# A gelu gate and a nine-way routed expert layer on one core: turned parameter rows, split scale chains, centred W2, and unit rows by a diagonal product

**Profiler page.** The page is one execution under the profiler, slowest core; times in us unless marked ns, Lnnn a source line. Parts: engine busy times, 40 slices in busy tenths (PEclk is TensorE's granted clock), DMA queues, the critical chain, the costliest instruction groups (busy, mean ns, idle before and its releaser), DMA issues.

```text
span 257.2 us, 4385 instructions
## 1 busy us (share of the span) xinstructions
PE 196.2 (76%) x1368; PEld 124.5 (48%) x1368; DVE 215.3 (84%) x563; ACT 137.8 (54%) x335; POOL 156.2 (61%) x174
## 2 busy tenths in 40 slices
PE   0215524998997977999699998799999799995520
PEld 0102211654564655666466675374667466564310
DVE  2634989579979896989899899999978999988755
ACT  0059922487857585793776366675954612503020
POOL 4322310267265433966966959559797794997932
PEclk9999999799999999999999999999999999998895
DMA  5897000040040040003001300130075013121022
GB/s 159 206 321 233 6 0 0 8 102 1 5 96 0 1 105 4 3 16 95 0 0 30 80 0 3 33 77 3 0 210 196 1 53 94 34 94 41 1 83 82
DMA packets 20955, 15.92 MB, mean 62 GB/s; under 512 B 6322, under 2 KB 20932, under 8 KB 20932
## 3 DMA queue, kind: packets, MB, share of 16 engines
q1 hardware_dynamic: 17360, 14.55, 20.3%
q10 hardware_dynamic: 3572, 1.08, 1.8%
HBM read 11.17 MB, written 4.46 MB: 61 GB/s over the span
## 4 chain that ended last, share of the span: by engine, by line
PE 36%; DVE 25%; DMA 11%; issue 9%; ACT 8%; ACTq 5%; SPq 3%; POOL 2%; DVEq 0%
PE hP L1182 11%; DMA mask<-onehots 8%; PE simP L1163 8%; ACTq L648 4%; DMA onehots<-ohT 3%; SPq L514 3%; PE yP L1224 3%; PE yP L1223 3%; PE yP L1222 3%; DVE smax L937 2%; DVE hm L1005 2%; DVE z L1021 2%; PE shortP L1198 2%; PE shortP L1139 2%; DVE out_sb L1057 2%
## 5 line engine op out<-in xcount | busy, mean ns | idle before, releaser
L1163 PE MATMUL simP<-uT 128*128 128x512 f16 (+3 forms) x288 | 56.8, 332 | 0.7 <-DVE smax L937 0.7
L606 POOL TENSOR_TENSOR hl<-hm,hh 128x512 f16<-128x512 f32 x32 | 39.1, 1222 | 25.5 <-ACT hh L744 25.5
L1182 PE MATMUL hP<-xmT,w1h 128*128 128x512 f16 x160 | 41.9, 385 | 5.8 <-issue 2.5
L1163 PEld LDWEIGHTS simP<-uT 128*128 128x128 f16 x288 | 25.9, 99 | 20.1 <-issue 2.9
L1224 PE MATMUL yP<-w2l,hh 128*128 128x256 f16 x128 | 35.5, 277 | 0.0
L1223 PE MATMUL yP<-w2h,hl 128*128 128x256 f16 x128 | 35.5, 277 | 0.0
L1222 PE MATMUL yP<-w2h,hh 128*128 128x256 f16 x128 | 35.5, 277 | 0.0
L749 ACT ACTIVATE z<-z,zb,zr 128x256 f32<-128x256 f32 x32 | 17.7, 593 | 25.2 <-DVE zb L1041 25.2
L595 POOL TENSOR_TENSOR xmT<-mixt,xmT 128x512 f16<-128x512 f32 x16 | 21.4, 1339 | 12.0 <-ACT xmT L715 11.8
L1131 PE MATMUL shortP<-ident,xn_st 128*128 128x128 f32 x64 | 14.0, 316 | 17.2 <-DVE xn_st L897 16.7
L937 DVE TENSOR_REDUCE smax<-simP 128x1 f32<-128x512 f32 (+3 forms) x48 | 26.1, 544 | 1.0 <-PE simP L1163 1.0
(11 more groups left out here) (156 smaller groups left out, 443.7 us busy)
## 6 DMA issues: line engine op xcount, KB each, us to landing
mask_sb<-onehots SPq DMA_DIRECT2D x16, 256.0 KB, 3.9
out<-out_sb SPq DMA_DIRECT2D x14, 256.0 KB, 2.2
x_sb<-in_L_attn_x SPq DMA_DIRECT2D x3, 1024.0 KB, 13.5
x_sb<-in_L_attn_x SPq DMA_DIRECT2D x4, 256.0 KB, 4.2
w1s<-in_L_ffn_W SPq DMA_DIRECT2D x2, 288.0 KB, 7.1
w2s<-in_L_ffn_W ACTq DMA_DIRECT2D x1, 512.0 KB
mask<-onehots SPq DMA_DIRECT2D x8, 64.0 KB, 3.8
tB<-onehots SPq DMA_DIRECT2D x16, 32.0 KB, 1.8
```

Of the source, the lines that this page charges most:

```text
L606: nc.gpsimd.tensor_tensor(hl[:, g, q - 1], hm[:, m % 4], hh[:, g, q - 1], ALU.subtract).then_inc(lo_done, 1)
L1163: last = mm(bank[:, 0:w], u[:, i * KD + k, t * P:(t + 1) * P], u[:, j * KD + k, lo * P:hi * P], start=(n == 0), stop=(n == len(terms) - 1))
L1182: last = mm(hP[H % 2][:, :], (w1h, w1l)[i][:, k, cols], xmT[:, b % 2, j * KD + k, g * GW:(g + 1) * GW], start=(n == 0), stop=(n == len(ter ...
```

**Timings so far.**

| what | before |
| --- | --- |
| time, median of 3 | 259.86 us |
| the profiled execution's own time, its span | 259.12 us, 257.2 us |
| busy: PE, DVE, ACT, POOL | 196.2, 215.3, 137.8, 156.2 us |
| PE busy in 0 to 18, 18 to 32, 32 to 42 us | 1.51, 7.84, 2.44 us |
| ACT busy in 18 to 32 us (14 us long) | 13.89 us |
| DVE busy in 32 to 42 us (10 us long) | 8.88 us |
| PE, DVE busy in 245 to 257.2 us | 0.70, 6.53 us |

**Reference program.**

```python
# x: (4, 1024, 256) float32; nine paths of 256 -> 64 -> 256
xn = (x - mean) / sqrt(var + 1e-5)                # by row of 256
# attention part
out = gelu(xn)
u = out / max(norm(out), 1e-12)                   # unit rows
ema_sim = u @ (ema / norm(ema))
sim = u @ u.T                                     # (1024, 1024) for each of 4 batches
seq_sim = max over earlier rows of sim            # row 0 takes ema_sim
novelty = exp(-tau * (w_seq * seq_sim + (1 - w_seq) * ema_sim))
attn = out * (1 - alpha + alpha * novelty)
# expert part
xm = k[0] * xn[t-1] + k[1] * xn[t] + k[2] * xn[t+1]
scores = tanh(xm @ Wo1 + bo1) @ Wo2 + bo2
e = argmax(scores)                                # one of 9 paths by row
y = (xm @ W1[e] + b1[e]) @ W2[e] + b2[e]
ffn = layernorm(xn + y) * gamma + beta
result = x + attn + ffn
```

**Modification.** The small parameters are loaded as 14 contiguous rows, turned by one transpose and kept as columns. W1 and W2 get a scale chain each, and the first loads come in another order. W2 and b2 get the mean of each row taken out, so that the rows of z, once the mean of xn (`zmean`) is added, have mean zero: ScalarE's `Square` with a running sum then gives their variance, in place of `bn_stats` and `bn_aggr`. The unit rows are turned and scaled at once: TensorE multiplies the gelu rows by a 128x128 diagonal of the reciprocal norms (made by ScalarE, for batch 0 by GpSimd). The last group goes row by row, with gamma and the row's scale on VectorE and beta added on GpSimd ahead of that. Batch 0 is normed in spans of 2, 3 and 3 tiles. The order tables are replaced by an explicit list of turns (`TURNS`) for every step.

```diff
-        unit_st = sb("unit_st", [P, 4, D])
+        unit_dg = sb("unit_dg", [P, 4, P])
...
+        spans = (slice(0, 2), slice(2, 5), slice(5, NT))
...
+        row_loads = [
+            (rows[0:6, :], mix_k.rearrange("j (k p) -> (j k) p", p=P)),
+            (rows[6:8, :], ema.rearrange("(k p) -> k p", p=P)),
+            (rows[8:12, :], b1[0:2 * NJ, :].rearrange("(j a) m -> j (a m)", a=2)),
+            (rows[12:13, 0:M], b1[E - 1:E, :]),
+            (rows[13:14, M:2 * M], bo1.rearrange("(o m) -> o m", o=1)),
+        ]
...
         # sync
             for i in range(NT // 2):
+                if i == NT // 2 - 1:
+                    for dst, src in w1_loads:
+                        sp.dma_start(dst, src).then_inc(w1_loaded, 16)
                 sp.dma_start(x_sb[:, 0, 2 * i:2 * i + 2], xv[0, :, 2 * i:2 * i + 2]).then_inc(x0_loaded[i], 16)
-            for dst, src in w1_loads:
-                sp.dma_start(dst, src).then_inc(w1_loaded, 16)
+            sp.dma_start(ema_row[:, :], ema.partition_broadcast(P)).then_inc(ema_loaded, 16)
+            for dst, src in router_loads:
+                sp.dma_start(dst, src).then_inc(router_loaded, 16)
...
         # gpsimd
+            def unit(n, t):
+                if n == 0:
...
+                    nc.gpsimd.tensor_scalar(unit_dg[:, t % 4], ident[:, :], rnorm[:, n % 2, t:t + 1], None,
+                                            ALU.mult).then_inc(unit0_ready, 1)
...
         # scalar: 14 loads are issued here in place of 20
-            for dst, src in small_loads:
-                act.dma_start(dst, src, allow_slow_non_contiguous=True).then_inc(small_loaded, 16)
             act.wait_ge(padded, 1)
+            for dst, src in row_loads:
+                act.dma_start(dst, src).then_inc(rows_loaded, 16)
+            for dst, src in knob_loads:
+                act.dma_start(dst, src).then_inc(knobs_loaded, 16)
             for dst, src in w2_loads:
-                act.dma_start(dst, src, allow_slow_non_contiguous=True).then_inc(w2_loaded, 16)
+                act.dma_start(dst, src).then_inc(w2_loaded, 16)
+            act.wait_ge(blank, 1)
+            nc.scalar.activation(junk[:, 0, 0:1], mhalf[:, 0:1], ACT.Gelu_apprx_tanh)
...
+            def w2_mean():
+                act.wait_ge(w2_loaded, 16 * len(w2_loads))
+                for j in range(NJ + 2):
+                    row = w2s[:, j, :] if j <= NJ else b2s[:, :]
...
+                    nc.scalar.activation(wide[:, j % 2], row, ACT.Copy, scale=-1.0 / D,
+                                         accum_out=nmean[:, j:j + 1]).then_inc(w2_means, 1)
...
             def unit(n, t):
+                if n == 0:
+                    return
...
-                nc.scalar.activation(unit_st[:, t % 4], out_sb[:, n, t], ACT.Copy,
+                nc.scalar.activation(unit_dg[:, t % 4], ident[:, :], ACT.Copy,
                                      scale=rnorm[:, n % 2, t:t + 1]).then_inc(unit_ready, 1)
...
+            def z_square(G, i):
...
+                nc.scalar.activation(wide[:, Y % 2], z[:, g, i], ACT.Square, bias=zmean[:, b, t:t + 1],
+                                     accum_out=zss[:, g, i:i + 1]).then_inc(zss_ready, 1)
...
         # vector
-            def w_max():
-
+            def w1_max():
+                dve.wait_ge(rows_kept, 1)
+                nc.vector.tensor_reduce(amax[:, 3:4], b1s, AX.X, ALU.max, apply_absolute_value=True)
                 dve.wait_ge(w1_loaded, 16 * len(w1_loads))
...
-            def z_stats(G, i):
-                dve.wait_ge(z_done, GT * G + i + 1)
-                need(dve, zmv_ready, G - 1)
-                nc.vector.bn_stats(zst[:, G % NG, i], z[:, G % NG, i]).then_inc(zst_ready, 1)
-
-            def z_var(G):
...
+            def z_var(G, i):
+                g, t = G % NG, z_span(G, i)
+                if not t:
+                    return
+                dve.wait_ge(zss_ready, GT * G + t.stop)
+                ts(zve[:, g, t], zss[:, g, t], 1.0 / D, sc[:, 13:14], ALU.mult, ALU.add).then_inc(zve_ready, 1)
...
+                if G == LAST_G:
...
+                    stt(xn_st[:, i], z[:, g, i], zmean[:, b, t:t + 1], gam[:, :], ALU.add,
+                        ALU.mult).then_inc(last_gamma, 1)
...
         # tensor
+            def rows_turn():
+                pe.wait_ge(rows_loaded, 16 * len(row_loads))
+                pe.wait_ge(consts, 1)
+                nc.tensor.transpose(yP[:, 0:14], rows[:, :], ident[0:14, 0:14]).then_inc(rows_turned, 1)
...
             def unit_turn(n, t):
...
                 for k in range(KD):
-                    last = nc.tensor.transpose(rows[:, k], unit_st[:, t % 4, k * P:(k + 1) * P], ident[:, :])
+                    last = mm(rows[:, k], out_sb[:, n, t, k * P:(k + 1) * P], unit_dg[:, t % 4], start=True, stop=True)
```

More of the change, by code:

```diff
@@ L32 @@
 NATURAL = 2.718281828459045
[L37 to L54, removed]
-)
@@ L57 @@
[L57 to L89, removed]
@@ L100 @@
-SETUP = ("ema_norm", "tap_max", "tap_scale", "constants", "w_max", "w_scale", "w1_high", "w1_low", "w2_high",
-         "w2_low", "tap_turn", "tap_top", "tap_spread", "w_turn", "w_top", "w_spread")
+TURNS = dict(
+    rows_turn=(2,),
+    rows_keep=(14,),
+    tap_max=(16,),
+    tap_turn=(5,),
+    tap_top=(17,),
+    tap_spread=(6,),
+    tap_scale=(18,),
+    w1_max=(20,),
+    w1_turn=(9,),
+    w1_top=(23,),
+    w1_spread=(11,),
+    w1_scale=(33,),
+    more_scale=(44,),
+    w1_high_a=(21,),
+    w1_high_b=(22,),
+    w1_low_a=(39,),
+    w1_low_b=(43,),
+    w2_mean=(18,),
+    w2_max=(21,),
+    w2_turn=(10,),
+    w2_top=(50,),
+    w2_spread=(21,),
+    w2_scale=(53,),
+    w2_high=(40,),
+    w2_low=(16,),
+    ema_norm=(42,),
+    ema_pow=(11,),
+    constants=(84,),
+    row_stats=(1, 2, 4, 5, 6, 9, 24, 25, 31, 32, 34, 35, 38, 45, 46, 52, 95, 100, 103, 105, 106, 107, 108, 109,
+        110, 127, 128, 155, 173, 175, 178, 185),
+    variance=(3, 8, 27, 0, 0, 54, 0, 0, 111, 0, 0, 189),
+    invert=(1, 2, 3, 0, 0, 13, 0, 0, 27, 0, 0, 47),
+    shift=(7, 12, 30, 0, 0, 65, 0, 0, 119, 0, 0, 195),
+    norm=(10, 11, 13, 15, 19, 36, 37, 41, 69, 71, 73, 75, 76, 77, 79, 80, 139, 156, 168, 169, 180, 181, 183, 186,
+        207, 225, 235, 243, 244, 248, 249, 251),
+    transpose=(1, 3, 4, 7, 8, 12, 13, 15, 29, 31, 32, 33, 35, 36, 37, 39, 72, 82, 84, 85, 88, 95, 96, 98, 101, 111,
+        119, 124, 125, 133, 135, 136),
+    gelu=(1, 2, 9, 11, 14, 24, 25, 27, 43, 45, 53, 54, 56, 65, 66, 67, 103, 118, 127, 128, 134, 137, 142, 143, 156,
+        169, 188, 194, 195, 203, 204, 205),
+    square=(3, 4, 15, 16, 17, 26, 28, 29, 47, 49, 55, 57, 62, 68, 69, 73, 104, 119, 129, 133, 135, 141, 145, 147,
+        158, 172, 196, 199, 200, 206, 207, 210),
+    keep_x=(5, 6, 7, 8, 10, 23, 31, 33, 48, 50, 51, 52, 58, 59, 60, 61, 110, 125, 130, 132, 136, 148, 149, 154,
+        168, 179, 190, 201, 211, 216, 220, 221),
+    bound_ss=(40, 60, 0, 91, 0, 205, 0, 263),
+    invert_ss=(6, 14, 0, 21, 0, 60, 0, 73),
+    tap0=(12, 13, 34, 35, 64, 70, 71, 76, 139, 144, 155, 157, 212, 214, 223, 225),
+    tap1=(22, 26, 47, 48, 87, 94, 114, 118, 199, 212, 218, 222, 266, 273, 278, 285),
+    tap2=(28, 29, 49, 55, 93, 121, 122, 123, 223, 224, 229, 239, 271, 277, 280, 290),
+    mix_hi=(19, 20, 39, 42, 86, 88, 90, 91, 166, 180, 191, 197, 219, 237, 239, 240),
+    mix_lo=(4, 5, 12, 17, 25, 28, 29, 30, 64, 66, 69, 71, 75, 80, 82, 89),
+    unit_hi=(32, 37, 38, 41, 46, 63, 74, 77, 92, 95, 97, 99, 102, 105, 106, 115, 171, 176, 182, 189, 209, 215, 226,
+        228, 229, 245, 253, 259, 263, 264, 265, 274),
+    unit_lo=(51, 57, 59, 70, 74, 86, 97, 99, 129, 131, 135, 136, 140, 152, 158, 159, 230, 236, 240, 247, 257, 268,
+        281, 291, 296, 303, 320, 322, 325, 340, 343, 370),
+    unit_turn=(16, 17, 19, 25, 27, 40, 41, 42, 56, 59, 61, 62, 66, 68, 69, 76, 110, 113, 115, 117, 128, 131, 139,
+        140, 143, 153, 161, 164, 167, 168, 169, 180),
+    unit=(7, 8, 9, 10, 15, 18, 19, 20, 81, 82, 83, 84, 94, 96, 98, 100, 167, 170, 174, 175, 178, 183, 184, 186,
+        217, 218, 234, 235, 236, 247, 254, 261),
+    inv=(64, 82, 137, 203),
+    ema_dot=(57, 103, 150, 207),
+    ema_sum=(126, 215, 305, 395),
+    sim=(22, 24, 26, 30, 34, 38, 43, 45, 50, 52, 54, 58, 63, 64, 67, 70, 77, 86, 89, 93, 94, 97, 99, 100, 114, 121,
+        123, 126, 132, 141, 142, 144, 147, 149, 157, 160, 166, 170, 171, 173, 177, 187, 188, 196, 197, 200, 204,
+        206),
+    sim_max=(62, 67, 72, 78, 81, 83, 92, 96, 113, 116, 125, 130, 134, 141, 149, 167, 171, 187, 188, 197, 200, 204,
+        209, 219, 237, 245, 250, 274, 275, 279, 283, 287, 292, 295, 311, 319, 324, 327, 333, 334, 358, 365, 371,
+        377, 379, 385, 391, 394),
+    familiar=(132, 221, 321, 396),
+    exponent=(31, 62, 97, 140),
+    gate=(138, 234, 330, 400),
+    router=(14, 44, 75, 78, 122, 138, 156, 181),
+    tanh=(36, 79, 117, 126, 198, 224, 250, 276),
+    keep_h8=(30, 80, 116, 159, 202, 241, 268, 278),
+    scores=(23, 47, 81, 91, 129, 145, 159, 183),
```

(115 more changed lines are left out.)

334 lines of the change are left out of this document (202 added, 132 removed).

**Predicted.** TensorE was taken to bound the middle, VectorE close behind, but neither end. 259.9 - 10 (start) - 4 (tail) - 1 (middle) = about 245 us, 8 times in 10 between 236 and 252 us.

**Outcome.** Change in run time: -5.3%.

The changed kernel took 245.82 us (median of 4 runs, 244.70 to 246.55), the kernel before 259.62 us beside it: 13.8 us less, a ratio of 0.9466 with a 95% interval of 0.9416 to 0.9516. The profiled execution took 246.55 us, its span is 244.8 us.

A forecast was written before the change was run, and what follows sets the result against it.

The forecast's parts named there:

- -10 us at the start: Front: first product with W1 about 10 us sooner by its separate chain and the new order, most of it reaching the end.
- -4 in the tail: Behind the last residual: row-by-row squares, variance, inverse root and last sums save 4 of the 8.42 us.
- -1 in the middle: Middle: VectorE's relief fills some of TensorE's gaps, against dearer products and 32 squares on ScalarE; net -1 us.
- 4 to 5 were forecast: Front, ScalarE: six fewer issues and a table load out of the way start gelu 4 to 5 us sooner.
- the issues: Front: ScalarE issues 20 loads until 15.48 us before its first gelu; six fewer, at roughly 0.75 us each.
- The table load: Front, ScalarE: taken out of the way, it helps start gelu 4 to 5 us sooner, together with six fewer issues.
- The chain that waits for W2: Front: the first product with W1 waits for W2 without needing it; separate chain and new order bring about 10 us.
- VectorE's 12.6 us of statistics: Middle: VectorE loses 12.6 us of statistics, most of it off TensorE's path.
- The diagonal product was to cost 4.7 us: Middle, TensorE: float32 product by a diagonal at 394 against 320 ns, 64 x 74 ns = 4.7 us more.
- The other side: Rival: dearer products and busier ScalarE lengthen the middle some 10%, losing the earlier start, near 263 us; slower given 0.04.

**Why the prediction came out right, and which of its steps did not.**

The change was forecast at 245 us and measured at 245.82, but of the three terms, -10 us at the start, -4 in the tail and -1 in the middle, none holds as it stands. Their errors cancel, and that the sum came within 1 us is luck. From the two traces: 16.56 us won ahead of the first product with W1, 5.56 us lost from there to the last residual, 1.40 us won behind it.

**The main cause.** The 13.8 us are three gains less one loss. Undone step by step, as ratios to the time before: with the loads, the joined scale chain, the transposes and VectorE's statistics all put back the kernel ran at 0.9843; with loads and scale chains as in the change at 0.9566; with the statistics on ScalarE too at 0.9232; with the diagonal product too, which is the change, at 0.9466 and, run again, 0.9382. In us of 260 that is -4 for order, tail, spans and centred W2 together, -7 for loads and chains, -9 for taking the statistics off VectorE, and +4 to +6 for the diagonal product, each to some 2 us; the sum is -14 to -16, as the change itself gave 0.9466 or 0.9382. VectorE's relief is the largest part: with its statistics alone put back the kernel took 252.66 us, 6.8 us more than the change, where the loads and the joined chain put back together cost 4.8 us.

**The start was to come 10 us sooner and to reach the end nearly in full.** It came 16.56 us sooner, and gelu 6.81 us sooner where 4 to 5 were forecast. That the issues cost ScalarE its start was right: with the loads put back alone, gelu started at 16.66 us and the kernel took 250.64 us. (ScalarE issued 19 loads before and issues 13 now; the texts ahead of the result say 20 and 14. The 13 also take 0.56 us each where the 19 took 0.77. The table load still stands between the last issue and gelu, with 1.28 us as before.) Three things in the step were wrong. It left out that the new order and the spans bring the first product forward too: with loads, scale chain, transposes and statistics all put back it still came at 34.60 us in place of 42.66, and only the other 8.6 us are the loads and chains. The chain that waits for W2 was worth 2.4 us of the first product and nothing at the end: with one joined chain the kernel took 244.0 us, no more than the change, though W2's own scales came sooner there. And an earlier start is not carried in full: with loads and chain put back the first product came 7.9 us later and the kernel took 4.8 us more than the change run beside it, 244.33 us.

**VectorE's 12.6 us of statistics were to be mostly off TensorE's path.** This step failed in its mechanism. In the middle of the kernel before, TensorE was busy for 47.28 and VectorE for 46.20 of 50 us, and the chain of waits went over both; 95% on the one is no reason to leave out the 92% on the other. 32 more `bn_stats` on VectorE, read by nothing, cost 2.9 to 5.1 us by themselves. With the statistics put back for good the chain of waits went from 60% TensorE and 14% VectorE to 40 and 31%, and the kernel took 6.8 us more. "Perfetto Trace Analysis" of the Trainium skill, section "Identifying the Most-Contended Engine", takes occupancy as a fair measure of how near its limit VectorE is, and not so for TensorE; VectorE's 92%, with the time that more work on it cost, agrees with that reading here.

**The diagonal product was to cost 4.7 us, by 394 against 320 ns for one.** The direction was right and the size too small. The 394 ns are the mean of two records, and the kernel before makes one float32 product there; the chain of waits has both records for it, start and duration in us:

```profile
33.94 0.58 PE yP L1117 x2
```

The 64 products are 128 records, the 64 transposes were 64, so the price of half a product was set against that of a whole transpose. Nor do such means add up, since the matmuls are pipelined: 64 transposes of 320 ns, 20.5 us in a row, kept TensorE busy for 14.2 us, and 128 records of 297 ns, 38.0 us in a row, for 20.5 us; a group's busy time counts overlapping records once, and not twice as was said ahead of the result. Busy time by tile, 14.18 against 8.72 us for 24 tiles, gives 7.3 us for 32, and with transposes put back the kernel took 239.9 us, 5.9 us less (3.9 to 6.1 by the ratios). "Perfetto Trace Analysis" of the Trainium skill says in "Transposes": "Ensure logical transpose operations use transpose, as opposed to a standard matmul." The runs agree by these 3.9 to 6.1 us, though the product also does the scaling, which the transposes leave to ScalarE. "FP8 and Floating Point Precision" of the same skill, "TensorE Precision Notes", counts four passes for a true float32 product. An estimate by that page is 8 x 128 columns at 1.2 GHz, 0.853 us, for a tile's two products; the chain of waits agrees, with 0.85 us for them in the stretch at the lower clock (0.45 us later on, at the full one).

**The middle was to come out at -1 us.** It came out at +5.56 us from first product to last residual, and at +2.45 us in the second profiled execution of the change (205.53 us). VectorE's relief is in it, and other parts took back more than it gave. In the profiled executions this stretch is 203.08 us in the kernel before; 211.03 us with loads, scale chain, transposes and statistics all put back (the slowest of four runs); 212.09 us with loads and scale chains as in the change; 203.82 us with the statistics on ScalarE too; and 208.64 or 205.53 us with the diagonal product too. So VectorE's relief took 8.3 us off and the diagonal product put 1.7 to 4.8 us on, and a first product 8.6 us sooner stretched it by only 1.1 us. The largest loss, 8.0 us, lies in what no run undid, the new order, the last group by rows, the three spans and the centred W2: behind the first product VectorE is busy for 195.7 us there, where it was 181.9, and 6.0 us of that had stood ahead of the first product. Which of these parts makes the loss was not tested.

**The tail was to bring 4 of 8.42 us.** It brought 1.4. The 8.42 us reach from the last residual to the last addition but one; the last starts at 254.5 us, 8.8 us behind the residual, and now at 242.1 us, 7.4 us behind it. Up to the end of the span it is 11.46 and 10.06 us. The last two additions of the kernel before (start us, us), and the four of the kernel after (shortest, median and longest in ns, first and last start):

```profile
254.16 0.75 DVE L1071 TENSOR_TENSOR out_sb<-out_sb,z 128x256 f32<-128x256 f32 x2
```

```profile
L1235 DVE SCALAR_TENSOR_TENSOR out_sb<-xn_st,zr,out_sb x4: 473/886/941, 238.3 to 242.1; 128x256 f32<-128x256 f32 x4
```

The step counted VectorE's operations and left out GpSimd, which holds gamma, beta and the last sums of the group before, and now four inverse roots in place of one and the four additions of beta: it is busy for 6.91 of the last 9.8 us. GpSimd's timeline of the kernel after at the end:

```profile
228.01 3.20 POOL L711 TENSOR_TENSOR z<-z,gam 128x256 f32<-128x256 f32 x4
231.17 1.59 POOL L721 TENSOR_TENSOR z<-z,bet 128x256 f32<-128x256 f32 x2
232.71 2.13 POOL L703 TENSOR_TENSOR zr<-zve,mhalf 128x1 f32<-128x1 f32 x3
234.82 0.72 POOL L721 TENSOR_TENSOR z<-z,bet 128x256 f32<-128x256 f32 x1
235.50 0.90 POOL L729 TENSOR_TENSOR out_sb<-out_sb,z 128x256 f32<-128x256 f32 x1
236.36 0.90 POOL L721 TENSOR_TENSOR z<-z,bet 128x256 f32<-128x256 f32 x1
237.22 0.90 POOL L718 TENSOR_TENSOR out_sb<-out_sb,bet 128x256 f32<-128x256 f32 x1
238.09 0.90 POOL L729 TENSOR_TENSOR out_sb<-out_sb,z 128x256 f32<-128x256 f32 x1
238.95 0.73 POOL L703 TENSOR_TENSOR zr<-zve,mhalf 128x1 f32<-128x1 f32 x1
239.65 2.26 POOL L718 TENSOR_TENSOR out_sb<-out_sb,bet 128x256 f32<-128x256 f32 x3
```

It shows no idle time from 228 us to 241.9 us, and the second of VectorE's four last additions waits for it for 0.83 us, until 240.50 us. Beside it VectorE's own row operations were longer: of the four additions the three that began by 241.25 us took 0.83 to 0.94 us, the last, begun when GpSimd had ended, 0.47 us. The tail alone was not undone in a run, so this is read from the trace.

**The other side, a middle 10% longer and 263 us,** did not come about: 208.64 against 203.08 us is 2.7% longer.
